# New orders of steps for the five engines of an eight-core kernel of two transformer blocks

**Profiler page.** One profiled execution on the slowest core, in us unless ns is written; L12 is line 12 of the kernel. 1 busy time (PEld: TensorE's weight loads), 2 busy tenths in 40 slices (PEclk: granted clock), 3 DMA queues, 4 the chain that ended last, 5 costly groups with the idle time before them and its releaser, 6 DMA issues. The chain is left out here.

```text
span 432.7 us, 10451 instructions; the slowest of 8 cores (426.3 to 432.7 us)
## 1 busy us (share of the span) xinstructions
PE 391.9 (91%) x3772; PEld 276.9 (64%) x3772; DVE 334.8 (77%) x759; ACT 299.1 (69%) x605; POOL 186.7 (43%) x288
## 2 busy tenths in 40 slices
PE   6689977999988999999999799988999999988877
PEld 5444433458875677565446577676777787677676
DVE  4778996884147585989998799998898998966645
ACT  1327774885335474865787788999899998969642
POOL 6277661000010032131586856755858573821102
PEclk9668998999999999999999899999999999999989
DMA  6633231400001112223001161010000101010000
GB/s 159 176 104 117 62 100 22 135 4 2 1 0 41 36 25 55 53 74 85 5 5 25 31 181 39 2 38 3 20 21 14 27 2 39 2 39 14 2 14 24
DMA packets 26929, 19.42 MB, mean 45 GB/s; under 512 B 4192, under 2 KB 23648, under 8 KB 26880
## 3 DMA queue, kind: packets, MB, share of 16 engines
q1 hardware_dynamic: 24288, 17.59, 15.5%
q10 hardware_dynamic: 2592, 1.18, 1.1%
HBM read 8.60 MB, written 0.52 MB: 21 GB/s over the span
## 5 line engine op out<-in xcount | busy, mean ns | idle before, releaser
L608 DVE TENSOR_REDUCE attention_row_max<-psum 128x2 f32<-128x512 f32 x128 | 81.9, 684 | 17.9 <-PE psum L523 17.1
L652 ACT ACTIVATE attention_prob<-psum 128x512 f32<-128x512 f32 x128 | 71.8, 599 | 27.9 <-PE psum L553 23.1
L1505 POOL TENSOR_TENSOR local_qk<-local_terms 128x256 f32<-128x256 f32 x64 | 46.4, 745 | 28.6 <-DVE local_terms L1330 28.5
L1517 POOL TENSOR_TENSOR local_rlength<-local_length_held,base_minus_half 128x8 f32<-128x8 f32 x32 | 53.4, 1669 | 2.7
L1457 ACT ACTIVATE local_prob_q<-psum,local_bias,local_rlength 128x128 f32<-128x128 f32 x128 | 48.6, 468 | 4.6 <-DVE local_bias L1365 4.3
L85 PE MATMUL psum<-local_w_qkv_parts,local_shifted_parts 128*128 128x512 f32 x144 | 46.1, 431 | 4.0 <-DVE local_terms L1330 1.5
L85 PE MATMUL psum<-network_hid,network_h_parts 128*128 128x512 f32 x192 | 47.2, 399 | 0.1
L553 PE MATMUL psum<-attention_q_stack,attention_k_stack 64*128 64x256 bf16 x256 | 41.6, 280 | 4.9 <-ACT attention_prob L652 2.3
L523 PE MATMUL psum<-attention_k_stack,attention_q_stack 64*128 64x256 bf16 x256 | 40.8, 283 | 3.3 <-DVE attention_row_max L608 1.9
L1330 DVE TENSOR_TENSOR local_terms<-psum,local_rotary 128x512 f32<-128x512 f32 x64 | 41.0, 682 | 0.8 <-ACT local_squares L1416 0.7
L85 PEld LDWEIGHTS psum<-network_hid,network_h_parts 128*128 128x128 f32 x192 | 35.1, 188 | 9.6 <-issue 1.7
(11 more groups left out here) (203 smaller groups left out, 955.2 us busy)
## 6 DMA issues: line engine op xcount, KB each, us to landing
attention_q_stack<-attention_qk_part SPq DMA_DIRECT2D x48, 64.0 KB, 2.0
attention_k_stack<-attention_qk_part SPq DMA_DIRECT2D x30, 64.0 KB, 2.0
local_v_middle<-local_v SPq DMA_DIRECT2D x12, 132.0 KB, 2.3
local_w_qkv<-in_local_w_qkv SPq DMA_DIRECT2D x2, 768.0 KB, 6.3
attention_k_stack<-attention_qk_part ACTq DMA_DIRECT2D x18, 64.0 KB, 2.3
network_whole<-in_ffn_h SPq DMA_DIRECT2D x1, 1024.0 KB, 6.1
network_hid<-in_ffn_h SPq DMA_DIRECT2D x1, 1024.0 KB, 5.6
gated_w<-in_gated_w SPq DMA_DIRECT2D x2, 384.0 KB, 4.0
```

Source lines behind the costliest of these rows:

```text
L608: self.nc.vector.tensor_reduce(self.row_max[m % 2][:, :, 2 * u + e], self.scores_q[e], AX.X, ALU.max).then_inc(self.max_found, 1)
L652: self.nc.scalar.activation(self.prob[u % 4][:, e, :, :], self.scores_k[e], ACT.Exp, scale=float(HD) ** -0.5).then_inc(self.exp_done, 1)
L1505: nc.gpsimd.tensor_tensor(to[:, :, e, :], own[:, :, e, :], other[:, :, 1 - e, :], ALU.add).then_inc(self.added, 1)
L1517: nc.gpsimd.tensor_tensor(self.rlength[m % T_RING][:, use, :], self.length2_held[:, use, :], self.consts["minus_half"][:, 0:LHEADS], ALU.p ...
```

**Timings so far.**

| what | value |
| --- | --- |
| time, median of three runs | 435.94 us (435.26 to 436.49) |
| span of the profiled execution, slowest core (5) | 432.7 us |
| spans of the eight cores | 426.3 to 432.7 us |
| mean granted clock of TensorE, by core | 0.968 to 0.984 |
| TensorE (PE) busy | 391.9 us, 91% |
| VectorE (DVE) busy | 334.8 us, 77% |
| ScalarE (ACT) busy | 299.1 us, 69% |
| GpSimd (POOL) busy | 186.7 us, 43% |
| load of h1 (`network_whole`, 1,024 KB), issue to landing | 6.1 us |
| load of h2 (`network_hid`, 1,024 KB), issue to landing | 5.6 us |
| DMA of a part into a stack (`attention_q_stack`, 64 KB) | 2.0 us |

**Task.**

```python
x = L0_attn_x                                   # 32 x 256 x 128
x = _layernorm(x + _L0_attn_ref(x, ...))        # 16 heads of 8, rotary, softmax over 256 keys
x = _layernorm(x + _L0_ffn_ref(x, ...))         # silu(x w1) * (x w2), two 512x512 gelu layers, w3
x = _layernorm(x + _L1_attn_ref(x, ...))        # 16 heads of 8, bias and head mask
x = _layernorm(x + _L1_ffn_ref(x, ...))         # 2 x [local attention, window 64, 8 heads of 64; gated gelu network]
return x
```

**Change tried.** The five lists are laid anew. Every list holds the same programs with the same number of steps as before (66 steps on SyncE, 754 on TensorE, 431 on VectorE, 475 on ScalarE, 137 on GpSimd); no instruction, buffer, semaphore or wait differs. What differs is how the steps of the programs are interleaved on each engine, in all stages. Within one program the steps keep their order.

```diff
--- before.py
+++ after.py
@@ -1822,130 +1822,135 @@
 ORDERS = {
     "sync": one_by_one(
-        "network 1, project0 3, network 1, project0 2, peaks0 1, project0 1, network 1, peaks0 1, project0 3, peaks0 "
-        "1, network 1, peaks0 1, project0 3, peaks0 1, project1 1, peaks0 2, loads 1, peaks0 1, project1 3, peaks1 1, "
-        "project1 3, peaks1 2, project1 3, peaks1 1, project1 1, loads 1, project1 2, peaks1 4, prep0 2, loads 1, "
-        "gated0 1, prep0 1, gated1 1, prep0 1, gated2 1, prep1 1, gated3 1, prep1 1, gated4 1, prep1 1, gated5 1, "
-        "prep1 1, gated4 1, gated5 1, gated6 1, gated7 1"),
+        "network 2, project0 1, network 1, project0 2, project1 1, network 1, project0 1, peaks0 1, project0 2, "
+        "peaks0 1, project0 3, peaks0 1, loads 1, peaks0 1, project0 2, peaks0 1, project0 1, peaks0 3, project1 4, "
+        "peaks1 1, project1 1, loads 1, project1 1, peaks1 1, project1 2, peaks1 1, project1 1, peaks1 1, project1 3, "
+        "peaks1 4, prep0 1, loads 1, prep0 1, gated0 1, prep0 2, gated1 1, gated2 1, prep1 1, gated3 1, prep1 1, "
+        "gated4 1, prep1 1, gated5 1, prep1 1, gated4 1, gated5 1, gated6 1, gated7 1"),
     "tensor": one_by_one(
-        "busy0 7, project0 2, busy0 1, project0 1, busy0 1, project0 3, rank0 2, busy0 2, rank0 2, busy0 1, rank0 3, "
-        "busy0 1, rank0 2, busy0 1, rank0 2, busy0 1, rank0 1, peaks0 1, rank0 2, project0 1, rank0 2, prob0 2, "
-        "project0 1, prob0 1, rank0 1, prob0 1, rank0 1, busy0 1, prob0 1, rank0 1, peaks0 1, prob0 1, rank0 1, "
...
-        "weigh1 1, score1 1, gated5 1, gated4 1, weigh1 3, turns1 1, gated5 1, score1 1, weigh1 2, gated5 1, weigh1 "
-        "1, gated5 1, weigh1 1, gated6 1, score1 1, weigh1 2, gated5 1, score1 1, weigh1 1, gated5 1, weigh1 1, "
-        "gated6 1, weigh1 4, busy2 1, weigh1 1, busy2 1, gated6 1, weigh1 1, gated6 1, gated7 1, gated6 1, gated7 1, "
-        "gated6 1, busy2 3, gated7 2, gated6 1, busy2 1, gated7 2, busy2 2, gated7 1, busy2 16"),
+        "busy0 3, project0 2, busy0 3, project0 1, busy0 2, project0 1, busy0 1, project0 1, busy0 2, project0 1, "
+        "rank0 5, busy0 1, rank0 2, busy0 1, rank0 4, peaks0 1, busy0 1, rank0 2, busy0 1, project0 1, rank0 1, busy0 "
+        "1, rank0 1, prob0 2, rank0 1, project0 1, peaks0 1, prob0 1, rank0 2, prob0 1, rank0 1, prob0 1, rank0 1, "
+        "prob0 1, project0 1, rank0 1, prob0 2, rank0 1, values0 1, prob0 1, rank0 1, prob0 1, rank0 1, project0 1, "
...
+        "2, turns1 1, weigh1 1, gated5 1, weigh1 2, gated4 1, gated5 1, weigh1 1, gated5 1, score1 1, weigh1 1, "
+        "score1 1, weigh1 1, gated6 1, weigh1 1, gated5 1, score1 1, weigh1 2, gated5 1, gated6 1, weigh1 3, busy2 1, "
+        "weigh1 1, gated6 1, weigh1 1, gated6 1, weigh1 1, gated6 1, gated7 1, busy2 4, gated7 1, busy2 1, gated6 1, "
+        "busy2 1, gated7 2, gated6 1, busy2 1, gated7 1, busy2 7, gated7 1, busy2 3, gated7 1, busy2 6"),
     "vector": one_by_one(
-        "project0 4, rests0 2, project0 1, rests0 1, project0 2, rank0 14, project0 1, rank0 2, project0 1, rank0 8, "
-        "project0 1, rank0 6, values0 1, rank0 5, project0 1, rank0 4, values0 1, rank0 4, close0 1, rank0 4, values0 "
...
-        "4, gated6 1, gated7 3"),
+        "project0 3, rests0 2, project0 2, rests0 1, project0 2, rank0 11, project1 1, rank0 5, project0 1, network "
+        "1, project0 1, rank0 9, project0 1, rank0 4, values0 1, rank0 5, project0 1, rank0 4, values0 1, rank0 3, "
...
+        "1, gated7 3, gated6 1, gated7 3"),
     "scalar": one_by_one(
-        "project0 2, stacks0 1, network 1, stacks0 2, project0 2, stacks0 1, network 1, stacks0 2, project0 3, "
-        "network 1, peaks0 1, prob0 2, network 1, prob0 2, peaks0 1, prob0 1, project0 1, network 1, prob0 1, "
-        "project0 1, network 1, prob0 2, project0 1, prob0 4, peaks0 1, prob0 1, network 2, prob0 6, peaks0 1, prob0 "
...
+        "project0 3, stacks0 3, project0 1, stacks0 2, network 1, stacks0 1, network 1, project0 1, network 1, "
+        "project0 2, peaks0 1, prob0 1, network 1, prob0 1, peaks0 1, network 1, prob0 4, project0 1, prob0 2, "
+        "project0 1, prob0 1, project0 1, network 2, prob0 4, peaks0 1, prob0 1, network 1, prob0 1, network 1, prob0 "
...
     "gpsimd": one_by_one(
-        "project0 5, network 1, project0 1, peaks0 1, project0 1, network 1, peaks0 1, project0 1, network 2, "
-        "project0 1, peaks0 1, network 1, project0 1, network 2, peaks0 1, project0 1, network 1, project0 1, peaks0 "
...
+        "project0 3, network 1, project0 3, network 1, peaks0 1, project0 1, network 1, peaks0 1, project0 2, peaks0 "
+        "1, network 1, project0 1, network 2, peaks0 1, project0 2, network 1, project0 1, peaks0 1, network 1, "
...
```

**Effect.** Change in run time: +3.7%.

The kernel after takes 451.78 us (median of four; the one before, on the same chip, 436.14): 1.0368 times as long, with a 95% interval of 1.032 to 1.0416. By that ratio it is 16.0 us more (the two medians are 15.6 apart). It was forecast at 434.3 us. One of the four executions after, of 471.93 us, fell into the chip's slower state and is left out of the ratio.

What follows compares the result with a forecast made beforehand. TensorE, busy 391.9 of 432.7 us, was taken as nearly full, with VectorE close beside it in the first attention, leaving only waits to change. Start -2.0, end +0.4, swaps zero: -1.6 us, giving 434.3 us, range 430.0 to 438.5.

Steps and rivals of the forecast that it cites:

- the sum: Whole kernel: waits only, as work is merely reordered; -2.0 at the start + 0.4 at the end = -1.6 us.
- the strongest way to the other side: Start: two 1,024 KB loads ahead of stack transfers, landing 3 us late, new waits mid-kernel, 438.5 us; chance of slower 0.25.
- No direction, zero: Between start and end: hundreds of swaps, put at zero with 3 us of spread.
- The gain of 2.0 us at the start: Start: first ranking product at about 16.3 us instead of 18.26, 2.0 us sooner, most of it carried on.
- The first parts were to come 1.6 us sooner: Start, VectorE: addition of first q and k goes ahead of the identity cast's 1.63 us DMA wait.
- moving the weight cast away: Start, ScalarE: 0.62 us cast behind v copy and part 2; TensorE's 5.15 us wait shrinks by 2 to 3.
- both engines are nearly full behind the start: First attention: VectorE 34.38 and TensorE 35.87 of 40 us busy, so most of the head start is carried on.
- The end: End of the kernel: fillers spread anew, about 0.23 us each, costing 0.4 us in the sum.
- seven fillers: End, TensorE: they stand in a 1.42 us wait, take 1.6 us and cost 0.2.
- one more ahead of the last turn: End, TensorE: one further filler, costing another 0.2 us.
- The six instead of sixteen fillers at the very end: Very end: trailing fillers fall from 16 to 6, worth nothing because the store ends behind them.

**Why the prediction was wrong.**

It forecast 434.3 us, faster by 1.6, and the kernel took 451.8 against 436.1, slower by 16.0.

**The main cause: urgent transfers behind bulk loads.** The new order on SyncE, put alone into the kernel before, cost 10.5 of the 16.0 us. It issues the loads of h1 and h2 (the two 512x512 layers' weights, 1,024 KB each) at 6.94 and 13.16 us; the first product that needs either is far off, while the 64 KB transfers of q's and k's parts hold up the first ranking. With those two loads alone moved, the kernel took 440.56 us, 6.1 more than before: on its slowest core q's parts 2 and 3 landed 6.7 to 8.5 us after their issue, instead of 2.0, and TensorE stood 6.18 us ahead of its first ranking product.

- **The step that failed: the sum put the early loads at zero.** The prediction named them only as the strongest way to the other side, at 438.5 us, with the stack transfers landing 3 us late and some waits in the middle. They landed 5 to 7 us late (6.9 to 9.0 us against 2.0, q's parts on the slowest core). Had it gone into the sum, the sign would have turned. An estimate from the kernel before would have come nearer: each load took some 6 us there, and a transfer issued 0.8 us behind one (13.16 and 13.95 us) that has to wait for all of it is some 5 us late. The Trainium skill, page "DMA: Bandwidth & Descriptors", section "Issuing engines are not separate DMA queues", says that DMAs from any engine run on the same 16 DMA engines and interleave. The trace agrees that ScalarE's own queue is no way round: k's transfers, issued there, took 6.9 to 8.1 us instead of 2.3.
- **The order on the issuing engine was left out of the sum.** Twelve DMAs for later stages now stand between the stacks of sequence 0 and those of sequence 1. SyncE issues them from 16.46 to 23.5 us, each for 0.43 to 1.01, while part 1 of sequence 1 is ready at 19.05 and goes out at 23.61. With the whole list the 64th row maximum of the first attention is 9.3 us late, with h1 and h2 alone 6.4, so some 3 us belong to the rest of the list (4.4 by the times, 10.5 less 6.1). That is a difference, and was not tried by itself. The second attention's weights moved by themselves cost 3.4 us, but the trace puts that mostly on h1, which then stood behind them: ScalarE waited 9.87 us at its cast on the slowest core.
- **"No direction, zero" for the hundreds of swaps behind the first attention was wrong.** With the first attention laid as before and all the rest new, the kernel took 440.12 us against 434.23, so 6.7 us come from there. Near the change from the second attention to the local attention TensorE has two new waits, 1.9 and 1.5 us, and one of 1.5 us has gone; in all its waits there grew from 4.7 to 8.0 us, half of the loss. Where the rest arises is open. With 10.5 this gives 17.2 us for the measured 16.0, within the intervals of the two ratios.
- **The gain of 2.0 us at the start did come at the start, in part, and was not carried on.** The first parts were to come 1.6 us sooner because the addition goes ahead of the identity cast. With only the new first steps of VectorE and ScalarE, the addition came 1.5 us sooner, the first row maximum 1.2, and the seventeenth was 0.7 us late. The time was 0.9985 of that before (0.9962 to 1.0009). In the kernel after, the addition came only 0.7 us sooner, and on the slowest core part 2 not at all (13.12 us against 13.14): ScalarE still issues three DMAs of k's part 1 ahead of it, from 10.82 to 13.07 us, so that moving the weight cast away freed nothing. That both engines are nearly full behind the start was taken as a reason for a gain to last; it was no such reason. With the first steps alone, TensorE's granted clock was 0.50 on all eight cores from 20 to 24 us, where it had been 0.77 to 1.00; the engine had been nearly idle just before its clock fell (on the slowest core busy for 0.67 us from 12 to 16), where in the kernel before that pause came 4 us earlier. That this clock is what took the head start is argued from the trace and was not tried.
- **The end came near in size, by luck.** The forecast had 0.4 us: 0.2 for seven fillers (matmuls whose results nobody reads) in a wait of 1.42 us, and 0.2 for one more ahead of the last turn. The slowest core lost 0.55 us there (7.95 instead of 7.4), but neither filler cost anything: the stretch that holds the seven, up to the last nine matmuls of the gated network, is 2.40 us long with and without them, and from the start of the last of the nine to that of the turn it is 0.86 us in both kernels. The 0.5 us lie among the nine matmuls themselves, of which the last three wait for VectorE's last part (0.23 us of idle time; before, all nine ran in a row). Five of the eight cores lose this, and the other three nothing. The six instead of sixteen fillers at the very end brought nothing, as forecast.
- **A cost that the sum did not have: VectorE beside GpSimd.** VectorE's small step on the second attention's weights now falls into the first ranking, next to GpSimd's memsets of the stacks. An instruction on 128x2 numbers took 2.80 us instead of 0.20, and the twelfth row maximum was 8.6 us late after 6.2 for the eleventh. Part of that was made up by the fifteenth (6.7). What it costs in the end was not tried by itself; at the 64th maximum the kernel after is 11.0 us late and the one with SyncE's list alone 9.3.

Putting the start of SyncE's list back into the kernel after (and VectorE's step on those weights with it) made it no faster but slower, 455.97 us: ScalarE and VectorE had been laid to use the early loads early, and then waited 5.62 and 3.00 us for them, and TensorE stood 6.75 us for a 16 KB transfer of row maxima that now went out just behind a row of loads. The five lists are one schedule.

**What to carry to other kernels.**

Ask of every bulk load which small urgent transfer is issued while it is in flight, and put the load behind it; here two loads ahead of such transfers cost 6 us out of 434, and a second issuing engine was no escape. An issue list is a strict order too: count what stands in it ahead of the next urgent transfer (0.43 to 1.01 us each here), and look at which engine waits for the load that was pushed back. When many lists are laid anew at once, size the rival by the longest transfer in front, give the part that can't be read a spread on the side of slower, and don't carry a head start to the end unless the stage behind it keeps its clock. Where a step of VectorE moves, look at what GpSimd does at that time.

**What the hardware showed that had not been expected.**

- 64 KB transfers issued within 3 us behind a 1,024 KB load, with another such load still in flight, landed in 6.9 to 9.0 us instead of 2.0 on the load's own queue, and in 6.9 to 8.1 instead of 2.3 on the other issuing engine's queue. The load behind others took longer too, 9.6 us instead of 5.6. With one load in flight and issued at least 5.1 us ahead (the run with the second attention's weights early), such transfers landed in 2.9 to 3.9 us. In the run with h1 and h2 alone early, on a core where h1 had landed, one issued 1.3 us behind h2 took 5.9 us.
- TensorE was busy for 1.22 us from 16 to 20 us and not at all from 20 to 24. Its granted clock, 0.51 and 0.50 there, stayed at 0.50 (1.2 GHz) in every stretch of 4 us up to 36, while it was busy for 3.81 and 4.00 us in the last two of them. A wait may so cost more than its length: with h1 and h2 alone early, where VectorE's step stays at its old place, the lateness grew from 5.7 us at the first row maximum to 7.4 at the twelfth. But it was 6.4 again at the 64th, and that the clock makes the growth is argued, not shown.
- Three small VectorE instructions (128x2 and twice 128x128 numbers), 0.20 to 0.28 us each before, took 2.5 to 2.8 us on all eight cores while GpSimd ran two memsets of 1.80 us, and ended within 0.04 us of the second.
